# Local attention: value matmuls of two pairs of heads in one group, with eight slots of transposed probabilities

## The edit

In steps divisible by four TensorE does the value matmuls of two pairs, items t - 8 to t - 5, one pair behind the other; in the even steps between it does none. The transposed probabilities get eight slots in place of four. The cosine products get one buffer in place of two, with a wait of GpSimd for its sum before, and the small table of scales, which is read before any cosine product is made, lies in that buffer.

```diff
-        tab, scales = sb("tab", [P, 4, J, DH]), sb("scales", [P, 4, DH])
+        tab = sb("tab", [P, 4, J, DH])
...
-        rot_cos, rot_sin = sb("rot_cos", [P, 2, D]), sb("rot_sin", [P, 2, D])
+        rot_cos, rot_sin = sb("rot_cos", [P, D]), sb("rot_sin", [P, 2, D])
+        scales = rot_cos[:, 0:4 * DH].rearrange("p (i d) -> p i d", i=4)
...
-        prob, probT = sb("prob", [P, 4, KEYS]), sb("probT", [P, 4, KEYS])
+        prob, probT = sb("prob", [P, 4, KEYS]), sb("probT", [P, 8, KEYS])
...
-                    pool.tensor_tensor(rot_cos[:, m, :].rearrange("p (h d) -> p h d", d=DH),
+                    pool.wait_ge(turn_done, n * (2 * J) + (2 * j + m + 2))
+                    pool.tensor_tensor(rot_cos[:, :].rearrange("p (h d) -> p h d", d=DH),
...
-                    pool.tensor_tensor(turned[:, j % 2, m, :], rot_cos[:, m, :], rot_sin[:, m, :], ALU.add)\
+                    pool.tensor_tensor(turned[:, j % 2, m, :], rot_cos[:, :], rot_sin[:, m, :], ALU.add)\
...
-                                       probT[:, (i + e) % 4, b * P:(b + 1) * P], start=(b == 0), stop=(b == blocks - 1))
+                                       probT[:, (i + e) % 8, b * P:(b + 1) * P], start=(b == 0), stop=(b == blocks - 1))
...
-                    if LAG_PV < t <= ITEMS + LAG_PV and t % 2 == 0:
+                    if LAG_PV < t - 2 <= ITEMS + LAG_PV and t % 4 == 0:
+                        weighted_values(n, t - LAG_PV - 3)
                         weighted_values(n, t - LAG_PV - 1)
...
-                act.activation(probT[:, i % 4, 0:N], t_bank[i % 2][:, 0:N], ACT.Copy).then_inc(probT_done[i % 2], 1)
+                act.activation(probT[:, i % 8, 0:N], t_bank[i % 2][:, 0:N], ACT.Copy).then_inc(probT_done[i % 2], 1)
...
-                dve.tensor_copy(probT[:, i % 4, 0:N], t_bank[i % 2][:, 0:N]).then_inc(probT_done[i % 2], 1)
+                dve.tensor_copy(probT[:, i % 8, 0:N], t_bank[i % 2][:, 0:N]).then_inc(probT_done[i % 2], 1)
```

## What the kernel has to compute

```python
def _layer(x, wqkv, qs, ksc, wo, lg, lb, w1, b1, w2, b2):
    h = shift_token(x)                        # half of each row comes from the row before
    q, k, v = split(h @ wqkv)                 # 8 heads of 64
    q, k = rotary_xpos(l2norm(q) * qs, l2norm(k) * ksc)
    # local_attention: windows of 256; a query sees the 256 keys before it and itself
    sim = einsum('bhwid,bhwjd->bhwij', q * 8, look_around(k))
    attn = softmax(where(mask, -finfo.max, sim))
    o = einsum('bhwij,bhwjd->bhwid', attn, look_around(v))
    x = x + o @ wo
    h = layernorm(shift_token(x)) * lg + lb
    a, g = split(h @ w1 + b1)
    return x + (a * gelu(g)) @ w2 + b2
```

## The kernel as it stood

| | |
|---|---|
| time, median of 3 runs | 3509.37 us (3504.64 to 3514.73) |
| the profiled execution | 3509.56 us, span 3507.9 us |
| granted TensorE clock, mean | 0.985 |
| TensorE matmuls busy | 3376.0 us (96%) |
| TensorE weight loads busy | 2571.9 us (73%) |
| VectorE busy | 1654.8 us (47%) |
| ScalarE busy | 1260.4 us (36%) |
| GpSimd busy | 907.2 us (26%) |

### One profiled run, no edit

One profiled execution on the slowest core, in us unless ns is written; L12 is line 12 of the kernel. 1 busy time (PEld: TensorE's weight loads), 2 busy tenths in 40 slices (PEclk: granted clock), 3 DMA queues, 4 the chain that ended last, 5 costly groups with the idle time before them and its releaser, 6 DMA issues. The chain is left out here.

```text
span 3507.9 us, 54143 instructions
## 1 busy us (share of the span) xinstructions
PE 3376.0 (96%) x18464; PEld 2571.9 (73%) x18464; DVE 1654.8 (47%) x3634; ACT 1260.4 (36%) x3138; POOL 907.2 (26%) x787
## 2 busy tenths in 40 slices
PE   7999988999999989999999999999999999999998
PEld 5777766777777667777777767777776777777776
DVE  4565656556555643333333265555555433333332
ACT  4455455555555411111111155555554111111111
POOL 2121115444444360000000054444443600000000
PEclk9999999999999999999999999999999999999999
DMA  2111121000000130000000010000001311111100
GB/s 87 59 54 46 69 82 50 25 26 25 26 25 28 55 100 30 31 30 31 30 30 32 29 47 25 26 25 29 25 25 55 99 31 31 30 31 30 30 13 13
DMA packets 106004, 137.57 MB, mean 39 GB/s; under 512 B 21994, under 2 KB 50650, under 8 KB 105708
## 3 DMA queue, kind: packets, MB, share of 16 engines
q1 hardware_dynamic: 101100, 125.29, 11.0%
q0 software_dynamic: 4608, 8.39, 1.7%
HBM read 83.33 MB, written 50.33 MB: 38 GB/s over the span
## 5 line engine op out<-in xcount | busy, mean ns | idle before, releaser
L19 PE MATMUL up_mlp<-hT_hi_mlp,w_hi_mlp 128*128 128x512 f32 (+1 forms) x1408 | 564.2, 401 | 21.4 <-DVE hT_lo_mlp L1515 17.3
L20 PE MATMUL up_mlp<-hT_lo_mlp,w_hi_mlp 128*128 128x512 f32 (+1 forms) x1408 | 561.6, 399 | 0.0
L21 PE MATMUL up_mlp<-hT_hi_mlp,w_lo_mlp 128*128 128x512 f32 (+1 forms) x1408 | 560.9, 398 | 0.0
L1523 DVE SCALAR_TENSOR_TENSOR u_mlp<-up_mlp,b_col_mlp,gelu_mlp 128x512 f32<-128x512 f32 (+1 forms) x176 | 132.2, 751 | 882.0 <-ACT gelu_mlp L1466 882.0
L1466 ACT ACTIVATE gelu_mlp<-up_mlp,b_col_mlp 128x512 f32<-128x512 f32 (+1 forms) x176 | 121.0, 687 | 1023.5 <-PE up_mlp L21 1023.4
L1053 ACT ACTIVATE prob_att<-score_att,low_att 128x384 f32<-128x384 f32 (+2 forms) x512 | 273.6, 534 | 242.9 <-DVE low_att L1122 180.0
L1122 DVE CUSTOM_DVE_ANT_0 score_att<-s_bank_att,mask_att,rnorm_att 128x384 f32<-128x384 f32 (+2 forms) x512 | 247.5, 514 | 232.9 <-PE s_bank_att L965 170.7
L19 PEld LDWEIGHTS up_mlp<-hT_hi_mlp,w_hi_mlp 128*128 128x128 f32 (+1 forms) x1408 | 262.7, 187 | 97.7 <-DVE hT_lo_mlp L1515 20.4
L19 PE MATMUL gen_att<-w_hi_att,hT_hi_att 128*128 128x512 f32 x768 | 320.5, 417 | 9.5 <-issue 8.7
L21 PEld LDWEIGHTS up_mlp<-hT_hi_mlp,w_lo_mlp 128*128 128x128 f32 (+1 forms) x1408 | 262.9, 187 | 70.0
L20 PEld LDWEIGHTS up_mlp<-hT_lo_mlp,w_hi_mlp 128*128 128x128 f32 (+1 forms) x1408 | 263.0, 187 | 67.4
(11 more groups left out here) (170 smaller groups left out, 5976.1 us busy)
## 6 DMA issues: line engine op xcount, KB each, us to landing
stage_shared<-in_L_ffn_w_dram SPq DMA_DIRECT2D x60, 256.0 KB, 4.1
x_cross<-in_x_dram SPq DMA_DIRECT2D x8, 1024.0 KB, 5.9
out_dram<-x_cross SPq DMA_DIRECT2D x32, 256.0 KB, 2.1
z<-z_cross SPq DMA_DIRECT2D x32, 256.0 KB, 2.1
rows_shared<-z SPq DMA_DIRECT2D x8, 1024.0 KB, 5.6
z_att<-z SPq DMA_DIRECT2D x8, 1024.0 KB
y<-rows_shared SPq DMA_DIRECT2D x32, 256.0 KB, 2.0
y<-z_att SPq DMA_DIRECT2D x32, 256.0 KB, 2.1
```

The costliest lines, as they stand in the source:

```text
L19: pe.matmul(out, lhs_hi, rhs_hi, start=first, stop=False)
L20: pe.matmul(out, lhs_hi, rhs_lo, start=False, stop=False)
L21: return pe.matmul(out, lhs_lo, rhs_hi, start=False, stop=last)
L1523: dve.scalar_tensor_tensor(out=u[0:r, :], in0=bank[pair_of(p, place(c, last))][0:r, :], scalar=b1_col[0:r, 0, c:c + 1], in1=gelu[0:r, :], ...
```

## Measured

Run time stayed within half a per cent, up by 0.3%.

The changed kernel took 3518.16 us in the median (3507.93 to 3525.81, 20 runs) against 3506.03 us for the kernel before (20 runs): ratio 1.003, 95% interval 1.0021 to 1.0038. The forecast was 3494 us, faster; it became about 11 us slower (ratio 1.003; 12.1 us between the two medians).

What follows compares the result with a forecast made beforehand. TensorE, busy 731.97 of 750 us in local attention, was taken to set the end. 128 saved departures gave 19 us, less 3 to 6 us for waits; forecast 3494 us, range 3484 to 3508.

Steps and rivals of the forecast that it cites:

- The saving: Local attention's value matmuls on TensorE: one departure fewer per joined group, about 0.15 us each, 128 x 0.15 = 19 us.
- the buffers cost next to nothing: Single cosine-product buffer costs little, as GpSimd already does product and sum in order; the eight slots add no work.
- the term for waits: Steps left without value matmuls: other engines may not keep up, taking off 0.15 to 0.4 us per sequence, 3 to 6 us.
- The way to be slower that the prediction named: Short steps 10, 14 and 22 each expose 0.7 us of waiting: 34 us against 19, about 3524 us; slower 0.06.

## Review

### Why the prediction was wrong

**The cause.** The change makes the kernel 0.3% slower (ratio 1.003) because three of the eight value groups that it moves had stood where TensorE would otherwise have had to wait for VectorE, and one more where the pipeline runs empty. In each sequence but the last of a layer it saves 8 x 0.15 = 1.2 us and loses 1.42 us to new waits; the last sequence of each layer became 2.5 to 2.75 us longer, savings counted. With only the five harmless joinings the kernel took 3498.91 us, ratio 0.9967; with only the other ones 3531.19 us, ratio 1.0065; with the new buffers and the old order 3508.49 us, ratio 1.0004. By the profiled executions these places make 14 x 0.22 = 3 us and 5.2 us in the two last sequences, 8 us of the 11; the rest is not traced to a place.

**The saving was right.** The prediction read 0.15 us for the departure from the value matmuls out of a group of four (0.37 us to the next group, 0.22 us of it streaming). The changed kernel shows 0.59 us for eight against 2 x 0.37, and 1.46 us for 24 against 2 x 0.80. The Trainium skill, page "TensorEngine Tiling (Array Packing)", section "Key Properties", says that a change of tiling mode drains TensorE. The 0.15 us at each change from a stationary operand of 128x64 to one of 128x128 agrees with that, though no run here shows the drain itself.

**That the buffers cost next to nothing was right.** GpSimd does product and sum in order, and the kernel with the new buffers alone ran as the one before.

**The step that failed is the term for waits**, what the prediction took off because other engines may not keep up with shorter steps: 0.15 to 0.4 us per sequence, 3 to 6 us in all. It measured 1.42 us in the sequence that was read, 20 us over 14 such; in each of the two last ones the loss also ate up the saving and left 2.5 to 2.75 us. The term was sized at step 18, where the kernel before, by the prediction's reckoning, already waited 0.26 us for VectorE. There the wait went away. The waits came up where the kernel before showed none, because it had none to show: its value matmuls filled them. At step 26 the row of the kernel before had the sign: VectorE's last low part started at 1038.10 us and took 0.69, so it ended at 1038.79, and the projection matmul that needs it started at 1038.84. It came just in time, with no slack, and ahead of it on TensorE stood 0.80 us of value matmuls that this low part didn't depend on: it starts 3.83 us after the step's scores before and 3.82 us after the change. To take such work away frees nothing, and to do it later costs it in full. At steps 12 and 16 it is the same on a smaller scale: VectorE starts its minima 0.91 to 0.92 us after the scores in both kernels. Without the value matmuls TensorE comes back for the next scores 0.25 to 0.31 us sooner, before the minima that these need.

**The way to be slower that the prediction named had the mechanism, not the places or the sizes.** It was waiting exposed at the short steps 10, 14 and 22, with 0.7 us each, 34 us in all, and slower got a chance of 0.06. Measured were 0.31 us behind step 10, 0.31 us behind step 14, nothing at step 22, and 0.8 us at step 26.

**The last sequence was not looked at.** It has no projections for a next one, so TensorE already waits there; with the value matmuls of step 34 moved behind the wait for VectorE's inverse, that wait grew from 0.59 to 1.42 us, the granted clock fell to 1.2 GHz around it in both layers, and in the first layer the 24 value matmuls behind it took 2.57 us instead of 1.46. The lower clock was the largest part there: 1.56 of the 2.47 us by which this sequence became longer. With the old order in the last sequences alone the kernel took 3510.53 us, ratio 1.0012, and the granted clock there stood at 2.4 GHz. The Trainium skill, page "TensorE: Matmul & The Clock Gate", section "HAM oscillation — how this bites in real kernels", tells of TensorE throttled again by waits between bursts of matmuls, longer ones than here. This trace shows the lower clock behind a shorter wait, 1.42 us, with one of 0.42 us before it and transposes between.

What stays open: the traces order the events at steps 12, 16 and 26, and the runs show that the loss sits with these joinings and the end; each of the three was not timed by itself.

### What to carry to other kernels

When work is moved within the queue of an engine that seems always busy, look at each place that it leaves: does what comes next wait for another engine, and when did that one deliver in the kernel before? If it delivered just in time, the work that is taken out was free there, and moving it costs its full length elsewhere. Join groups only where the next instructions need nothing that is made meanwhile; here five places of eight gave 0.33%, and all eight cost 0.3%. The end of a loop, where the pipeline empties, has to be read apart from its middle.

### What the runs showed of the hardware that was not expected

In the last sequence of the first layer TensorE waited 0.42 us and, after a few transposes, 1.42 us; behind that the granted clock stood at 1.2 GHz for about 3.4 us (mean 0.57 over the 4 us from 1223), and so the wait cost about as much again: 24 value matmuls took 1.1 us longer and the four transposes ahead of them 0.45 us longer (1.01 us to the next group, 0.56 before). It isn't certain to happen. In the changed kernel itself a wait of 1.43 us earlier in that sequence, and one of 1.44 us in the second layer's, were followed by the full clock. In the kernel with only the harmful joinings the same wait of 1.42 us in the first layer was followed by transposes and value matmuls at full speed, and in the second layer by slow ones:

```profile
1227.26 0.63 PE L948 MATMUL gen_att<-ident,inverse_att 128*128 128x128 f32 x4 [1.42 <-DVE inverse_att L1159]
...
2722.06 1.09 PE L948 MATMUL gen_att<-ident,inverse_att 128*128 128x128 f32 x4 [1.43 <-DVE inverse_att L1159]
```

The clock also goes with the time from run to run: over the 20 runs of the changed kernel its mean went from 0.988 in the shortest (3507.93 us) to 0.983 in the longest (3525.81 us), and which waits a low clock follows is not settled here.
